# Adding a bias to rows in on-chip memory: four accumulating DMAs in place of four GpSimd additions

## The chip, the cores and the metric

The kernel runs on all 8 cores of one Trainium2 chip. Every core runs the same program on its own half of one of four sequences, and the cores exchange nothing. The metric is device time in microseconds of the slowest core. A core has these engines, each with its own queue of instructions: TensorE (PE; its weight loads are listed as PEld), VectorE (DVE), ScalarE (ACT), GpSimd (POOL) and SyncE (SP), which here only issues transfers. GpSimd can issue transfers too. All transfers run on the core's 16 DMA engines. Engines wait for each other through semaphores.

## The reference

On x of shape (4, 1024, 1024) and a context of shape (4, 1024, 512), in float32, three layers follow each other, each behind a layer norm and each added to its input:

- a recurrent mixer: `a = tanh(n(x) Wa + ba)`, `b = tanh(n(x) Wb + bb)`, `h = a h + b` along the sequence, then `x = x + n(x) + h Wout + bout`
- an attention whose weights come from the context alone: `x = x + n(x) softmax(q k)^T`
- a product with eight factor matrices: `mixed = sum over r of n(x) F_r`, then `x = x + mixed / sqrt(8) + bias`

The last line is the one that matters here. `bias` has 1024 values and is added to every row of x.

## The kernel before

A core holds its 512 rows as four tiles `rows[:, t, :]` of 128 rows by 1024 columns (`OWN = 4`, t from 0 to 3). They are updated in place by all three layers and stored at the end.

The eight factor matrices are summed first, as their products with the same rows can be taken at once. The sum is cut into two halves of 512 columns (h) and four pieces (a) of 256 input rows, 512 KB each. Two pieces, (0, 3) and (1, 0), are summed by accumulating DMAs that GpSimd issues (`add_factors`, line 336, 14 transfers). The other six pieces are summed on VectorE: SP loads a 512 KB addend into one of eleven places (`STAGE_OF`, line 82; `staged`, line 205), and `add_staged` (line 608) adds it. Then the piece is scaled and split into two halves of float16 (`high_factors` on ScalarE, line 498, and `low_factors` on VectorE, line 658), for which the largest value is needed: `factors_max` (line 486), `largest_spread` (lines 621 and 623), a transpose on TensorE (`spread_largest`, line 817) and `scale` (lines 629 to 639).

The last layer's products go by groups (`GROUPS`, line 50). Group 0 is the whole of the left 512 columns; groups 1 to 4 are the four pieces of the right ones. For each group g and tile t TensorE makes the product (`ffn`, line 724) in a bank of PSUM, and VectorE adds it to the rows: `result(t, g)`, line 669. A bank may be written again only when its last result was read; `BANKS` (line 66) gives the order in each of them. The product of tile 2 in group 1 (F21) follows the result of tile 3 in group 0 (F30), and F31 follows F01.

Every engine's order is written out by hand, and every engine works in that order. The end of GpSimd's is `mean(7)`, `deviation(15)` (the last layer norm of tile 3; its last step is `shift`, line 322), then `add_bias(0)` to `add_bias(3)`. `add_bias(t)` waits for the loaded copy of the bias (`fbias_all`, 128 equal rows, 512 KB, SP's line 274, issued behind all factor loads) and for `xn3_ready`, that is, until ScalarE has read tile t for the norm (line 364). VectorE's order there is `low_xn3(3)`, `largest_spread(4)`, one `add_staged`, `scale(4)`, `result(0, 0)`, `result(1, 0)`, `result(2, 0)`, `low_factors(1, 2)`, one `add_staged`, `result(3, 0)`, one `add_staged`, `result(0, 1)` and so on. Each result waits for its product and for `bias_added`. SP ends with the stores of the finished rows (line 283).

Of the kernel before, what the change touches and what calls it, by code (L numbers as in the profile page):

```python
# [22 lines left out]
P = 128  # L23
# [13 lines left out]
XT = FRONT + OWN  # L37
KD, KC, MT = D // P, C // P, T // P
F_HALVES, F_PIECES = D // HALF, 4
OWN_STAGES, STAGES = 4, 11  # L40
F_ROWS = KD // F_PIECES
BIAS_HI, BIAS_LO = S, S + 32
WOUT_ROWS = 112
# [44 lines left out]
def build_program():  # L88
# [15 lines left out]
    with ExitStack() as stack:  # L104
# [3 lines left out]
        def sem(name):  # L108
            return stack.enter_context(nc.semaphore(name))

        def sems(name, n):
# [30 lines left out]

        mix_hs = sb("mix_hs", [P, 2, OWN * P], F16)
        gate_a, gate_b = sb("gate_a", [S, HALF]), sb("gate_b", [S, HALF])
        fbias_all = sb("fbias_all", [P, D])
        ident = sb("ident", [P, P])
        ones = sb("ones", [P, P])
        w_spread = sb("w_spread", [P, P])
# [16 lines left out]

        ctx_loaded, x_loaded = sems("ctx_loaded", KC * SHARE), sems("x_loaded", XT)
        wqk_loaded, cols_loaded = sems("wqk_loaded", KC), sem("cols_loaded")
        wab_loaded, wout_loaded, fbias_loaded = sem("wab_loaded"), sem("wout_loaded"), sem("fbias_loaded")
        f_loaded = [sems(f"f_loaded{h}_", F_PIECES) for h in range(F_HALVES)]
        f_added = {piece: sem(f"f_added{piece[0]}_{piece[1]}") for piece in BY_DMA}  # L170
        stage_loaded, stage_added = sems("stage_loaded", STAGES), sem("stage_added")
# [20 lines left out]
            sem("gates_done"), sem("gates_ready"), sem("hs_ready"), sem("carry_ready"))  # L192
        mix_consts, hs_hi, hs_lo = sem("mix_consts"), sem("hs_hi"), sem("hs_lo")
        residual_ready, mixer_done, x1_ready = sem("residual_ready"), sem("mixer_done"), sem("x1_ready")
        attend_done, attend_read, x2_ready, bias_added = (
            sem("attend_done"), sem("attend_read"), sem("x2_ready"), sem("bias_added"))

        w_max = sems("w_max", MATRICES)
        w_spread_ready, w_all, w_step = sem("w_spread_ready"), sem("w_all"), sem("w_step")
# [43 lines left out]
        @block.sync  # L243
        def _(sp):
            for h in range(SHARE):
                for k in range(KC):
                    if h == 0:
                        sp.dma_start(wqkT[:, k, :, :], wqk_in[k]).then_inc(wqk_loaded[k], 16)  # L248
                    sp.dma_start(ctxT[:, h, k, :], ctx_in[h, k]).then_inc(ctx_loaded[h * KC + k], 16)  # L249
            with nc.allow_non_contiguous_dma(reason="four words for each partition"):  # L250
                sp.dma_start(cols[:, :], cols_in).then_inc(cols_loaded, 16)
            for i in range(FRONT):
                sp.dma_start(front[:, i, :], x_in[i]).then_inc(x_loaded[i], 16)  # L253
            sp.dma_start(wabT[:, :, :], wab_in).then_inc(wab_loaded, 16)
            sp.dma_start(woutT, wout_in).then_inc(wout_loaded, 16)
            for i in range(OWN):
                sp.dma_start(rows[:, i, :], x_in[FRONT + i]).then_inc(x_loaded[FRONT + i], 16)
            for h, a in BY_DMA:
                sp.dma_start(f_piece(h, a), f_in[h, a, 0]).then_inc(f_loaded[h][a], 16)
            for n, (h, a, r) in enumerate(BY_VECTOR):  # L260
                if r == 1:
                    sp.dma_start(f_piece(h, a), f_in[h, a, 0]).then_inc(f_loaded[h][a], 16)
                if uses_before(n):
                    sp.wait_ge(stage_added, uses_before(n)[-1] + 1)
                elif STAGE_OF[n] < 2:
                    sp.wait_ge(energy_done, MT)
                elif STAGE_OF[n] < 4:
                    sp.wait_ge(probs_turned, MT)
                elif STAGE_OF[n] == 4:
                    sp.wait_ge(gates_done, 2)  # L270
                elif STAGE_OF[n] < 7:
                    sp.wait_ge(xn1_turned, FRONT)
                sp.dma_start(staged(n), f_in[h, a, r]).then_inc(stage_loaded[STAGE_OF[n]], 16)
            sp.dma_start(fbias_all[:, :], fbias_in.partition_broadcast(P)).then_inc(fbias_loaded, 16)
            for g, (h, _, end) in enumerate(GROUPS):
                for t in range(OWN):
                    if end == F_PIECES:

                        parts = 2 if (t, g) == (OWN - 1, len(GROUPS) - 1) else 1
                        for part in range(parts):  # L280
                            at = slice(h * HALF + part * HALF // parts, h * HALF + (part + 1) * HALF // parts)
                            sp.wait_ge(out_ready, g * OWN + t + part + 1)
                            sp.dma_start(out[t][:, at], rows[:, t, at]).then_inc(stored, 16)
            sp.wait_ge(stored, 16 * (OWN * F_HALVES + 1))

        @block.gpsimd
        def _(gp):
            gp.memset(ident[:, :], 0.0).then_inc(pool_consts, 1)
            gp.memset(minus_half[:, :], -0.5).then_inc(pool_consts, 1)
            gp.wait_ge(pool_consts, 2)  # L290
            gp.affine_select(out=ident[:, :], in_=ident[:, :], compare_op=ALU.not_equal, fill=1.0, base=0,
                             pattern=[[-1, P]], channel_multiplier=1).then_inc(ident_ready, 1)

            def mean(n):

                totals = row_total[:, n, :]
                if n < OWN:
                    gp.wait_ge(x1_ready, n + 1)
                    gp.tensor_scalar(minus_mean[:, n:n + 1], totals[:, 0:1], -1.0 / D, None, ALU.mult)\
                      .then_inc(mean_ready, 1)  # L300
                else:
                    gp.wait_ge(attend_read, max(ATTENDS.index((n - OWN, h)) for h in range(2)) + 1)
                    gp.tensor_scalar(minus_mean[:, n:n + 1], totals[:, 0:1], totals[:, 1:2], -1.0 / D, ALU.add,  # L303
                                     ALU.mult).then_inc(mean_ready, 1)

            def deviation(n):
                if n < XT:
                    gp.wait_ge(ln_spread, n + 1)
                else:
                    gp.wait_ge(squares_ready, n - XT + 1)  # L310
                    gp.tensor_scalar(spread[:, n:n + 1], squares[:, n - XT:n - XT + 1], XN_SCALE ** -2 / D,  # L311
                                     EPS * XN_SCALE ** -2, ALU.mult, ALU.add).then_inc(square_spread, 1)
                    gp.wait_ge(square_spread, n - XT + 1)
                gp.tensor_tensor(rstd[:, n:n + 1], spread[:, n:n + 1], minus_half[:, :], ALU.pow).then_inc(ln_rstd, 1)  # L314
                gp.wait_ge(ln_rstd, n + 1)
                if FRONT <= n < XT:
                    gp.tensor_scalar(grown[:, n:n + 1], rstd[:, n:n + 1], 1.0, None, ALU.add).then_inc(ln_grown, 1)
                if n < XT:
                    gp.tensor_scalar(shift[:, n:n + 1], moments[:, n, 0:1], rstd[:, n:n + 1], -1.0, ALU.mult,
                                     ALU.mult).then_inc(ln_shift, 1)  # L320
                else:
                    gp.tensor_scalar(shift[:, n:n + 1], minus_mean[:, n - XT:n - XT + 1], rstd[:, n:n + 1], None,  # L322
                                     ALU.mult).then_inc(ln_shift, 1)


            issued = []

            def add_factors(count):
                for _ in range(count):
                    h, a = ORDER_BY_DMA[len(issued)]  # L330
                    r = 1 + issued.count((h, a))
                    if r == 1:
                        gp.wait_ge(f_loaded[h][a], 16)
                    else:
                        gp.wait_ge(f_added[h, a], 16 * (r - 1))
                    gp.dma_start(f_piece(h, a), f_in[h, a, r], accum_op=ALU.add).then_inc(f_added[h, a], 16)  # L336
                    issued.append((h, a))

            def add_bias(t):
                gp.wait_ge(fbias_loaded, 16)  # L340
                gp.wait_ge(xn3_ready, t + 1)
                gp.tensor_tensor(rows[:, t, :], rows[:, t, :], fbias_all[:, :], ALU.add).then_inc(bias_added, 1)

            deviation(0), deviation(1), deviation(2), deviation(3), deviation(4), deviation(5), deviation(6)
            deviation(7), add_factors(8), mean(0), mean(1), add_factors(1), deviation(8), deviation(9), add_factors(1)
            mean(2), mean(3), add_factors(1), deviation(10), deviation(11), add_factors(3), mean(4), deviation(12)
            mean(5), deviation(13), mean(6), deviation(14), mean(7), deviation(15), add_bias(0), add_bias(1)
            add_bias(2), add_bias(3)

# [166 lines left out]
        def _(dve):  # L516
# [144 lines left out]
            def result(t, g):  # L661
                h = GROUPS[g][0]
                at = slice(h * HALF, (h + 1) * HALF)
                dve.wait_ge(ffn_done, g * OWN + t + 1)
                dve.wait_ge(bias_added, t + 1)
                if GROUPS[g][1]:

                    dve.wait_ge(out_ready, (g - 1) * OWN + t + 1)
# [3 lines left out]
            def last_result(part):  # L672
                t, g = OWN - 1, len(GROUPS) - 1
                at = slice(part * HALF // 2, (part + 1) * HALF // 2)
                dve.wait_ge(ffn_done, g * OWN + t + 1 + part)
                dve.wait_ge(bias_added, t + 1)
                if GROUPS[g][1]:
                    dve.wait_ge(out_ready, (g - 1) * OWN + t + 1)
                row = rows[:, t, GROUPS[g][0] * HALF + at.start:GROUPS[g][0] * HALF + at.stop]
# [211 lines left out]
```

## Time and profile before

| | |
|---|---|
| Time, median of 3 runs | 193.93 us (191.86 to 204.55) |
| The profiled execution: time | 191.91 us |
| Its span on the slowest core (core 3) | 190.4 us |
| Spans of the 8 cores | 185.1 to 190.4 us |
| Busy: PE, DVE, ACT, POOL | 164.2, 141.7, 102.4, 52.4 us |
| Moved by DMA | 44.15 MB |

The span is from the first to the last instruction on the slowest core. Busy times are sums over the whole span; what an engine's wait costs is read from its place in the order of time. In a timeline a row that ends in `x3` merges three neighbours of one kind, its time runs from the start of the first to the end of the last, and what stands in brackets is how long the engine sat idle before and what released it.

### The profile page before, as it was taken

Reading aid. Unit: us, or ns where it says so; the run is one execution under the profiler, and the core shown is the slowest. Engines: PE = TensorE matmul, PEld = TensorE weight load, DVE = VectorE, ACT = ScalarE, POOL = GpSimd, SP = SyncE. Lnnn points to the kernel's source line nnn. Section 1 sums busy time; section 2 is a strip of 40 time slices with the busy share of each in tenths; the row PEclk is TensorE's granted clock in tenths of the full one; section 3 lists DMA queues with packets and bytes.
Section 4 is the critical chain, followed back from the end, with each engine's and each line's share of the span. In section 5 each row is a group of like instructions: output and inputs, shape, how many; then the busy total and the mean of one; then the engine's idle time right before and its main releaser. Section 6 shows DMA issues by size and latency. Waiting matters only on the chain.

```text
span 190.4 us, 2751 instructions; the slowest of 8 cores (185.1 to 190.4 us)
## 1 busy us (share of the span) xinstructions
PE 164.2 (86%) x718; PEld 84.1 (44%) x718; DVE 141.7 (74%) x217; ACT 102.4 (54%) x122; POOL 52.4 (28%) x77
## 2 busy tenths in 40 slices
PE   6999769777999877778598999999989699799992
PEld 6543454354444532344473445354534254333441
DVE  1006757664999979998099958899999759997843
ACT  0005897799997979594982087955216422002200
POOL 1001415601111122848201134005003999000000
PEclk9998889999998889999999999999999999999987
DMA  4989999999999999999999999999870000510015
GB/s 88 268 274 346 301 366 329 317 276 279 318 275 308 287 306 278 318 300 291 303 272 324 302 309 315 362 337 305 241 223 12 0 0 0 166 58 2 0 56 164
DMA packets 13966, 44.15 MB, mean 232 GB/s; under 512 B 1680, under 2 KB 2448, under 8 KB 13952
## 3 DMA queue, kind: packets, MB, share of 16 engines
q1 hardware_dynamic: 11936, 36.64, 57.9%
q0 software_dynamic: 2016, 7.34, 19.6%
q8 instruction: 6, 0.10, 0.2%
q14 instruction: 8, 0.07, 0.1%
HBM read 41.88 MB, written 2.10 MB: 231 GB/s over the span
## 4 chain that ended last, share of the span: by engine, by line
PE 29%; DMA 27%; issue 12%; DVE 10%; POOL 7%; ACT 7%; SPq 5%; DVEq 0%; POOLq 0%; ACTq 0%
PE ps L724 26%; DMA f_sum<-f_in 20%; DMA rows<-x_in 7%; POOL rstd L314 3%; DVE stats L526 3%; PE ps L718 3%; DVE f_sum L608 2%; ACT front L364 2%; SPq L249 2%; SPq L253 2%; POOL shift L322 2%; ACT f_first L498 1%; POOL spread L311 1%; POOL f_sum L336 1%; SPq L248 1%
## 5 line engine op out<-in xcount | busy, mean ns | idle before, releaser
L724 PE MATMUL ps<-pt_hi,turned_b 128*128 128x512 f16 x128 | 40.3, 379 | 2.1 <-DVE turned_b L575 1.2
L608 DVE TENSOR_TENSOR f_sum<-f_sum,stage 128x1024 f32<-128x1024 f32 x20 | 26.6, 1328 | 0.4
L724 PE MATMUL ps<-f_sum,turned_a 128*128 128x512 f16 (+1 forms) x102 | 22.9, 379 | 1.9 <-DVE rows L669 1.6
L724 PE MATMUL ps<-pt_lo,turned_b 128*128 128x512 f16 x64 | 24.3, 379 | 0.0
L336 POOL DMA_DIRECT2D f_sum<-f_in x14 | 12.4, 908 | 42.3 <-DMA f_sum<-f_in 39.5
L724 PE MATMUL ps<-f_first,turned_a 128*128 128x512 f16 x96 | 21.6, 379 | 0.7 <-DVE f_first L658 0.7
L724 PEld LDWEIGHTS ps<-pt_hi,turned_b 128*128 128x128 f16 x128 | 12.6, 98 | 16.5 <-issue 2.8
L314 POOL TENSOR_TENSOR rstd<-spread,minus_half 128x1 f32<-128x1 f32 x16 | 11.8, 738 | 25.4 <-DVE spread L533 24.2
L718 PE MATMUL ps<-ident,front 128*128 128x128 f32 x96 | 13.1, 285 | 4.7 <-ACT front L364 4.7
L757 PE MATMUL ps<-kT,qT 128*128 128x512 f32 x32 | 15.8, 628 | 1.6 <-DVE rows L570 1.6
L776 PE MATMUL ps<-turned_a,wabT 128*128 128x512 f32 x32 | 15.5, 608 | 1.7 <-ACT turned_a L432 1.7
L669 DVE SCALAR_TENSOR_TENSOR rows<-ps,w_s,rows 128x512 f32<-128x512 f32 x19 | 13.8, 747 | 3.6 <-PE ps L724 3.1
L724 PEld LDWEIGHTS ps<-f_sum,turned_a 128*128 128x128 f16 x102 | 9.7, 100 | 14.9 <-issue 7.4
L392 ACT ACTIVATE front<-rows,minus_mean 128x1024 f32<-128x1024 f32 x8 | 9.2, 1145 | 12.0 <-POOL minus_mean L303 10.9
L734 PE MATMUL ps<-turned_b,wqkT 128*128 128x512 f32 x32 | 15.6, 645 | 0.0
L364 ACT ACTIVATE front<-rows,shift,rstd 128x1024 f32<-128x1024 f32 x8 | 9.9, 1238 | 10.1 <-POOL shift L322 10.1
L718 PEld LDWEIGHTS ps<-ident,front 128*128 128x128 f32 x96 | 11.3, 146 | 9.1 <-issue 8.7
L526 DVE BATCH_NORM_STATS2 stats<-front 128x6 f32<-128x512 f32 x8 | 5.1, 685 | 13.6 <-DMA front<-x_in 13.6
L724 PEld LDWEIGHTS ps<-f_first,turned_a 128*128 128x128 f16 x96 | 9.3, 98 | 11.7 <-issue 1.2
L498 ACT ACTIVATE f_sum<-f_sum,w_s 128x1024 f16<-128x1024 f32 x4 | 4.6, 1148 | 18.4 <-DVE w_s L639 12.0
L486 ACT ACTIVATE woutT<-f_sum 128x1024 f32<-128x1024 f32 x8 | 8.4, 1053 | 10.8 <-DVE f_sum L608 10.6
L718 PE MATMUL ps<-ident,probs 128*128 128x128 f32 x64 | 8.8, 287 | 3.8 <-ACT probs L419 3.1
(88 smaller groups left out, 268.9 us busy)
## 6 DMA issues: line engine op xcount, KB each, us to landing
stage<-f_in SPq DMA_DIRECT2D x20, 512.0 KB, 12.5
f_sum<-f_in POOLq DMA_DIRECT2D x14, 512.0 KB, 9.2
front<-f_in SPq DMA_DIRECT2D x9, 512.0 KB, 12.0
f_sum<-f_in SPq DMA_DIRECT2D x8, 512.0 KB, 17.0
turned_b<-ctx_in SPq DMA_DIRECT2D x8, 256.0 KB, 6.2
front<-x_in SPq DMA_DIRECT2D x4, 512.0 KB, 9.8
rows<-x_in SPq DMA_DIRECT2D x4, 512.0 KB, 14.5
probs<-f_in SPq DMA_DIRECT2D x4, 512.0 KB, 9.4
```

The lines of the kernel that those rows point to most:

```text
L314: gp.tensor_tensor(rstd[:, n:n + 1], spread[:, n:n + 1], minus_half[:, :], ALU.pow).then_inc(ln_rstd, 1)
L336: gp.dma_start(f_piece(h, a), f_in[h, a, r], accum_op=ALU.add).then_inc(f_added[h, a], 16)
L364: return nc.scalar.activation(dst, src, ACT.Identity, bias=shift[:, n:n + 1], scale=rstd[:, n:n + 1])
L392: nc.scalar.activation(front[:, t % 2, :], rows[:, t, :], ACT.Square, bias=minus_mean[:, n:n + 1], accum_out=squares[:, n:n + 1]).then_inc ...
L526: V.bn_stats(stats[:, n, 6 * h:6 * h + 6], src[:, h * HALF:(h + 1) * HALF]).then_inc(ln_parts, 1)
L608: V.tensor_tensor(f_piece(h, a), f_piece(h, a), staged(n), ALU.add)\
L669: V.scalar_tensor_tensor(rows[:, t, at], bank(f"F{t}{g}"), w_s[:, FACTORS + g, 3:4], rows[:, t, at], ALU.mult, ALU.add).then_inc(out_ready, 1)
L718: last = nc.tensor.transpose(pair(event)[:, k * P:(k + 1) * P], src[:, k * P:(k + 1) * P], ident[:, :])
L724: done = mm(ps, stationary(a), moving(b), start=first and n == 0, stop=last and n == 2)
L734: last = mm(pair(f"Q{h}")[:, i * HALF:(i + 1) * HALF], wqkT[:, k, i, :], ctxT[:, h, k, :], start=k == 0, stop=k == KC - 1)
L757: last = mm(pair(f"E{m}")[:, h * HALF:(h + 1) * HALF], qT[:, m * P:(m + 1) * P], kT[:, h * HALF:(h + 1) * HALF], start=True, stop=True)
L776: done = mm(bank(f"G{g}"), wabT[:, k, :], xn1T[:, k, :], start=k == 0, stop=k == KD - 1)
```

## The change

`fbias_all`, its load and its semaphore are gone. In the place of each GpSimd addition GpSimd issues a DMA that reads the bias from device memory, the same 4 KB for each of the 128 partitions, and adds it into the tile `rows[:, t, :]`. Each of the four DMAs has its own semaphore, for which the results wait in place of the counter. The wait for `xn3_ready` and every engine's order stay. The space of the copy goes to a fifth buffer of `stage`, with a semaphore for a twelfth place; `STAGE_OF` is unchanged.

```diff
-OWN_STAGES, STAGES = 4, 11
+OWN_STAGES, STAGES = 5, 12
...
-        fbias_all = sb("fbias_all", [P, D])
...
-            sp.dma_start(fbias_all[:, :], fbias_in.partition_broadcast(P)).then_inc(fbias_loaded, 16)
...
             def add_bias(t):
-                gp.wait_ge(fbias_loaded, 16)
+
                 gp.wait_ge(xn3_ready, t + 1)
-                gp.tensor_tensor(rows[:, t, :], rows[:, t, :], fbias_all[:, :], ALU.add).then_inc(bias_added, 1)
+                gp.dma_start(rows[:, t, :], fbias_in.partition_broadcast(P), accum_op=ALU.add)\
+                  .then_inc(bias_added[t], 16)
...
-                dve.wait_ge(bias_added, t + 1)
+                dve.wait_ge(bias_added[t], 16)
```

The last pair of lines stands twice, in `result` and in `last_result`.

## Rows read from the trace of the kernel before

**Rows 1.** The chain of waits, 150 to 191 us: start, length, what.
```profile
157.05 2.20 issue
159.25 0.29 DVE w_most L629
...
166.05 1.46 PE ps L724 x6
```

**Rows 2.** VectorE's timeline, 150 to 176 us: start, length, line, operation, operands.
```profile
150.18 1.23 DVE L608 TENSOR_TENSOR f_sum<-f_sum,stage 128x1024 f32<-128x1024 f32 x1
...
155.61 0.41 DVE L623 TENSOR_SCALAR w_spread<-ones,w_most 128x128 f32<-128x128 f32 x1
155.94 3.38 DVE L608 TENSOR_TENSOR f_sum<-f_sum,stage 128x1024 f32<-128x1024 f32 x1
...
160.64 2.07 DVE L669 SCALAR_TENSOR_TENSOR rows<-ps,w_s,rows 128x512 f32<-128x512 f32 x3
162.63 1.27 DVE L658 SCALAR_TENSOR_TENSOR f_sum<-f_sum,w_s 128x1024 f16<-128x1024 f32 x1
163.82 1.22 DVE L608 TENSOR_TENSOR f_sum<-f_sum,stage 128x1024 f32<-128x1024 f32 x1
164.95 0.74 DVE L669 SCALAR_TENSOR_TENSOR rows<-ps,w_s,rows 128x512 f32<-128x512 f32 x1
...
173.42 0.29 DVE L623 TENSOR_SCALAR w_spread<-ones,w_most 128x128 f32<-128x128 f32 x1
```

**Rows 3.** Single lines, 608 and 342: count, shortest, median and longest in ns.
```profile
L608 DVE TENSOR_TENSOR f_sum<-f_sum,stage x20: 1212/1220/3381, 38.6 to 163.8; 128x1024 f32<-128x1024 f32 x20
...
L342 POOL TENSOR_TENSOR rows<-rows,fbias_all x4: 2336/2832/3414, 150.2 to 158.2; 128x1024 f32<-128x1024 f32 x4
```

**Rows 4.** GpSimd's timeline, from two stretches between 150 and 162 us.
```profile
150.21 8.02 POOL L342 TENSOR_TENSOR rows<-rows,fbias_all 128x1024 f32<-128x1024 f32 x3
...
155.90 5.63 POOL L342 TENSOR_TENSOR rows<-rows,fbias_all 128x1024 f32<-128x1024 f32 x2
```

**Rows 5.** TensorE's timeline, 156 to 172 us, and its table of waits, 150 to 191.
```profile
156.72 0.27 PE L817 MATMUL ps<-ident,w_spread 128*128 128x128 f32 x1
156.82 5.34 PE L724 MATMUL ps<-f_first,turned_a 128*128 128x512 f16 x24
162.00 2.75 PE L724 MATMUL ps<-f_sum,turned_a 128*128 128x512 f16 x12
166.05 1.46 PE L724 MATMUL ps<-f_sum,turned_a 128*128 128x512 f16 x6 [1.30 <-DVE rows L669]
...
PE ps L724 <- DVE rows L669: 1.6, 2, 1.3
```

**Rows 6.** SP's timeline of issues, 110 to 191 us.
```profile
161.46 26.57 SPq L283 DMA_DIRECT2D out<-rows  x9
```

**Rows 7.** ScalarE's timeline, 130 to 180 us.
```profile
150.34 1.24 ACT L364 ACTIVATE front<-rows,shift,rstd 128x1024 f32<-128x1024 f32 x1 [3.60 <-POOL shift L322]
```

**Rows 8.** Single lines, 336: issues of GpSimd's accumulating DMAs, in ns.
```profile
L336 POOL DMA_DIRECT2D f_sum<-f_in x14: 853/860/1187, 34.9 to 100.3; - x14
```

**Rows 9.** Windows: length, busy time by engine, TensorE's clock, DMA share, GB/s.
```profile
38.00:112.00 74.00, 62.06 (x278) 33.23 (x279) 60.61 (x74) 56.12 (x71) 20.66 (x31) 0.96 1.04 297
150.00:162.00 12.00, 10.20 (x52) 5.16 (x52) 8.55 (x15) 4.46 (x5) 11.53 (x5) 1.00 0.00 0
```

**Rows 10.** DMA queues: packets, MB, time of their packets as share of 16 engines.
```profile
q1 hardware_dynamic: 11936, 36.64, 57.9%
q0 software_dynamic: 2016, 7.34, 19.6%
```

**Rows 11.** Landings in us: line 336 (shortest, median, longest), then issues with KB each.
```profile
DMA to landing us min/median/max: 8.5/9.2/13.7
...
out<-rows SPq DMA_DIRECT2D x7, 256.0 KB, 3.0
...
fbias_all<-fbias_in SPq DMA_DIRECT2D x1, 512.0 KB, 6.2
```

More of the change, by code:

```diff
@@ L167, in build_program @@
         wqk_loaded, cols_loaded = sems("wqk_loaded", KC), sem("cols_loaded")
-        wab_loaded, wout_loaded, fbias_loaded = sem("wab_loaded"), sem("wout_loaded"), sem("fbias_loaded")
+        wab_loaded, wout_loaded = sem("wab_loaded"), sem("wout_loaded")
         f_loaded = [sems(f"f_loaded{h}_", F_PIECES) for h in range(F_HALVES)]
@@ L194, in build_program @@
         residual_ready, mixer_done, x1_ready = sem("residual_ready"), sem("mixer_done"), sem("x1_ready")
-        attend_done, attend_read, x2_ready, bias_added = (
-            sem("attend_done"), sem("attend_read"), sem("x2_ready"), sem("bias_added"))
+        attend_done, attend_read, x2_ready = sem("attend_done"), sem("attend_read"), sem("x2_ready")
+        bias_added = sems("bias_added", OWN)
         w_max = sems("w_max", MATRICES)
@@ L675, in last_result @@
                 dve.wait_ge(ffn_done, g * OWN + t + 1 + part)
-                dve.wait_ge(bias_added, t + 1)
+                dve.wait_ge(bias_added[t], 16)
                 if GROUPS[g][1]:
```

## The prediction

> **What bounds the kernel now.** The kernel takes 191.91 us in the profiled execution, of which 190.4 are span. I went from the whole to the place of the change. The chain of waits, in order of time, shows which engine sets the end: from 157.05 on an unexplained 2.20 us, at 159.25 VectorE's `scale(4)` and its results, and from 166.05 TensorE [rows 1]. VectorE's timeline shows what the 2.20 us are: one `add_staged` that starts at 155.94 and takes 3.38 us [rows 2], where twenty of the same form have a median of 1.22 [rows 3]. GpSimd's timeline names the cause: the third bias add starts at 155.90 and three of the four end by 158.23 [rows 4]. So VectorE's add sat 2.16 us and ran its 1.22 from about 158.1; the fourth bias add, started beside it, took the excess itself (the four take 2.34 to 3.41 us, [rows 3]). The two engines exclude each other here. The small `w_spread` operation just before shows the same, less: 0.41 us against 0.29 for its twin [rows 2].
>
> TensorE's timeline shows what VectorE's delay costs [rows 5]. At about 164.75 it has finished 12 products of group 1 and can go on only when `result(3,0)` has emptied the bank that tile 2 takes next; it stands 1.30 us. The table of waits has two such waits, 1.6 us in all, and no other for a result. From 166.05 on TensorE is the bound, so whatever moves `result(3,0)` moves the end nearly one for one.
>
> **The change, part by part.**
>
> *SP.* The load of the copy goes: it was the last of the loads, with nothing behind it on SP until the first store at 161.46 [rows 6], and its 512 KB came in after every factor piece. Zero. The fifth stage buffer is named by no entry of `STAGE_OF`: zero.
>
> *GpSimd's adds go.* VectorE gets back 2.16 us of the add and 0.12 of `w_spread`. It cannot use all: the largest value that follows needs TensorE's transpose, 156.72 plus 0.27 [rows 5], so `scale(4)` starts near 157.1 in place of 159.25: 2.15 us earlier. `result(0,0)` then wants to start at 160.64 - 2.15 = 158.5, and `result(3,0)`, if nothing else waits, at 162.8; the products that it reads end at 162.16, so that is allowed. ScalarE's `high_factors(1,2)` moves with the scale. Without a new wait this is worth TensorE's 1.6 us and no more, as TensorE is then the bound.
>
> *Four accumulating DMAs come.* All stand where the adds stood, the first at 150.2 [rows 4]. An issue takes 0.86 us in the median [rows 8], so the fourth begins near 152.8; its own wait (`xn3_ready` of tile 3) ends at 151.58 [rows 7]. Nothing is queued behind them on GpSimd. What is new is that the sum is ready only when the DMA lands.
>
> The trace has 14 accumulating DMAs of the same 512 KB on the same queue, all beside a full load: the engines are busy for the whole of 38 to 112 us and empty in 150 to 162 [rows 9]. Two numbers have to be taken out of them.
> - *Transfer.* Queue 0 moved 7.34 MB in 19.6% of 16 engines' span [rows 10]: 0.196 x 190.4 / 14 = 2.67 us with all engines for each. Queue 1 needs 0.579 x 190.4 / 36.64 x 0.524 = 1.58 us for a plain 512 KB, 0.79 for a 256 KB store. An accumulation costs 1.7 times a plain transfer. That is the lower end; sharing the engines packet for packet with queue 1 it is 2.67 + 1.58 = 4.25, the upper end. I take 2.67, as the engines are empty here.
> - *The rest, from issue to landing.* The fastest of the 14 landed after 8.5 us [rows 11]; less 4.25 of shared transfer leaves 4.25. The lower end is a store on empty engines, 3.0 - 0.79 = 2.2 us. I take 4.25, because its row is the same operation on the same queue.
>
> So the tiles land at 150.2 + 4.25 + 2.67 = 157.1, then 159.8, 162.5 and 165.1 as the four follow each other on the same engines. `result(0,0)` at 158.5 does not wait. `result(1,0)` waits until 159.8. The stores of these two results are issued by about 160.5 and take 0.79 us each of the same engines, so tile 2 lands near 164.1 and tile 3 near 166.7. `result(2,0)`, which wanted to start at 159.8, starts at 164.1. Behind it in VectorE's order stand `low_factors(1,2)` and one `add_staged`; by [rows 2] `result(3,0)` follows the start of `result(2,0)` by 0.66 + 1.19 + 1.13 = 2.98 us: 167.1, just behind the landing of tile 3. Before it was 164.95. The end moves by +2.1 us: the 2.15 that VectorE gets back are spent, and as much again.
>
> What it meets on the way: SP's stores of group 0 go later but have some 20 us; the last `add_staged`, ScalarE's maximum and `scale(5)` move by the same 2.1, and TensorE with them. TensorE has no later wait for a result that could take any of it back [rows 5].
>
> **Sum:** 191.9 + 2.1 = 194.0 us, +1.1%. The profiled execution is at the fast end of the runs shown (191.86 to 193.93, and one of 204.55), 1% under their median of 193.93.
>
> Could VectorE hold up the issues, as it holds up GpSimd's arithmetic? The 14 issues took 853 to 1187 ns beside a VectorE that was busy for 60.6 of 74 us [rows 8, 9]; the most that they show is 0.33 us over the median. An `add_staged` that starts at 150.18 for 1.23 us [rows 2] is all that could hold the first one; held to its end, every landing would come 1.2 us later, and the time would be 195.2. That stays inside the range.
>
> **The rivals.**
>
> *A. The rows are there in time.* If an accumulation on empty engines moved as fast as a plain load and its start cost what a store's does, the last tile would land at 150.2 + 2.2 + 4 x 1.58 + 1.6 for the stores = 160.3, no result would wait, and TensorE's 1.6 us would be the gain: 190.3 us. For it: the starts were never seen without load. Against it: 2.67 us is engine time, not waiting time. With the short start alone (2.2) and 2.67 each, tile 2 lands at 161.2 or later and tile 3 at 164.7, so `result(3,0)` gains 0.25 us only: 191.7. Such a rule stands in the Trainium skill (DMA: Bandwidth & Descriptors, Anatomy of one DMA — SWDGE (gpsimd) path): about 2.0 us fixed and bytes at 436 GB/s, 3.2 us for 512 KB. By it, as an estimate, the four would land 1.2 us apart between 153.4 and 157.0, and the time would be A's. The 8.5 us at the least here do not bear it out for accumulations. Chance 0.15.
>
> *B. Slower by over 2%.* All 128 rows of a bias DMA read the same 4 KB of memory, which no accumulation of before did. The one load that did took 6.2 us to land [rows 11]; less 2.2 of start and 1.58 of the load ahead of it, its transfer was 2.4 us, 0.85 over a plain one. Put on each accumulation that is 3.5 us; tile 3 then lands at 150.2 + 4.25 + 4 x 3.5 + 1.6 = 170.05, `result(3,0)` is 5.1 us late, and the time is 197.0. It passes 2% once a DMA takes 3.2 us of the engines: (164.95 + 3.9 - 1.6 - 154.45) / 4. Against it: the slow reads may hide under the accumulation, which is longer than they are. At the full 4.25 it would be 8.1 us and 200. Chance 0.20.
>
> *C. Nothing to see:* the landings happen to give `result(3,0)` its old place within 0.3 us. 191.9, chance 0.05. The forecast keeps 0.60.
>
> **How the numbers follow.** The forecast's own range is 191.7 (start 2.2) to 195.8, where B begins; it stays inside 2%, which is 3.9 us and about what a measurement of this kernel can tell from no change. The range is 190.3 to 197.2, from A to B's centre; half of B, about half of A and a run like the 204.55 stay out. Faster by over 2% would take 3.9 us where TensorE's waits for results are 1.6: 0.02. Same: the forecast, A, C and a little of B less that: 0.77. Slower: B and the worst of the forecast, 0.21.
>
> **What would show it.** Right: the `add_staged` behind `w_spread` takes 1.2 us; the DMAs land some 2.7 us apart, the first near 157; VectorE stands idle before `result(2,0)`, released by a DMA; TensorE's wait for `result(3,0)` grows from 1.30 to about 3.4. Wrong on the gain: that `add_staged` still takes over 3 us, or `scale(4)` doesn't start earlier. Wrong on the landings: VectorE's new idle time is near nothing (A), or tile 3 lands behind 168.9 (B).

## The result and the profile after

The changed kernel takes 196.36 us in the median of five runs (195.81 to 198.5), against 193.93 of before (five runs, 191.86 to 204.55). The ratio is 1.0163, its 95% interval 1.0103 to 1.0222: slower, by 1.0 to 2.2%, and whether by more than 2% stays unclear. The forecast was 194.0 us and +1.1%, its range 190.3 to 197.2.

The profiled execution took 195.81 us; its slowest core (core 2) spans 194.3 us, 3.9 more than before. The code has moved up by a line: L607 is `add_staged`, L668 `result`, L657 `low_factors`, L723 `ffn`, L816 `spread_largest`, L340 the new DMA. VectorE's timeline of after, to be held against [rows 2]:

```profile
155.62 1.22 DVE L607 TENSOR_TENSOR f_sum<-f_sum,stage 128x1024 f32<-128x1024 f32 x1
156.90 0.29 DVE L628 TENSOR_REDUCE w_most<-ps 128x1 f32<-128x128 f32 x1
...
158.30 1.41 DVE L668 SCALAR_TENSOR_TENSOR rows<-ps,w_s,rows 128x512 f32<-128x512 f32 x2
162.15 0.75 DVE L668 SCALAR_TENSOR_TENSOR rows<-ps,w_s,rows 128x512 f32<-128x512 f32 x1 [2.44 <-DMA rows<-fbias_in]
162.81 1.27 DVE L657 SCALAR_TENSOR_TENSOR f_sum<-f_sum,w_s 128x1024 f16<-128x1024 f32 x1
164.01 1.22 DVE L607 TENSOR_TENSOR f_sum<-f_sum,stage 128x1024 f32<-128x1024 f32 x1
166.75 0.75 DVE L668 SCALAR_TENSOR_TENSOR rows<-ps,w_s,rows 128x512 f32<-128x512 f32 x1 [1.52 <-DMA rows<-fbias_in]
```

The gain and its loss stand below each other. The `add_staged` of 3.38 us takes 1.22, and `scale(4)` starts at 156.90 where it started at 159.25. Two results follow at once, without a wait. Then VectorE stands idle twice, for the DMAs of tiles 2 and 3, and `result(3,0)` starts at 166.75: 1.8 us later than the 164.95 of before.

The DMAs themselves: line 340 by itself (count, shortest, median and longest issue in ns, first and last start), its landings, the queue's row of the page, and the chain of waits (start, length, what).

```profile
L340 POOL DMA_DIRECT2D rows<-fbias_in x4: 910/1371/1672, 150.0 to 151.9; - x4
...
DMA to landing us min/median/max: 6.1/9.5/14.7
```

```profile
q0 software_dynamic: 2592, 9.44, 26.1%
```

```profile
151.92 14.73 DMA rows<-fbias_in
...
166.75 0.76 DVE rows L668
...
167.85 9.42 PE ps L723 x30
```

The chain that ended at 159.25 with VectorE [rows 1] now runs through the fourth DMA, from its issue at 151.92 to its landing at 166.65. Queue 0 kept all engines busy for 0.261 x 194.3 = 50.7 us; less the 37.3 of before [rows 10], the four DMAs took 13.4, or 3.35 us each. The shortest landing, 6.1 us, less one such transfer leaves a start of about 2.75 us. Over the eight cores of this execution a DMA took 3.0 to 3.4 us in the same way, and the first one landed after 5.0 to 6.1 us.

TensorE's timeline of after, and its one wait for a result, as in [rows 5]:

```profile
161.81 3.12 PE L723 MATMUL ps<-f_sum,turned_a 128*128 128x512 f16 x12
167.85 11.09 PE L723 MATMUL ps<-f_sum,turned_a 128*128 128x512 f16 x36 [2.92 <-DVE rows L668]
178.78 0.27 PE L816 MATMUL ps<-ident,w_spread 128*128 128x128 f32 x1
178.89 11.09 PE L723 MATMUL ps<-f_sum,turned_a 128*128 128x512 f16 x54
```

TensorE goes on at 167.85 instead of 166.05 (+1.8). But the transpose for `w_spread`, which was at 174.90, is at 178.78 (+3.9): between the two TensorE lost another 2.1 us without any wait. The windows say why (length, busy time and instructions of PE, PEld, DVE, ACT and POOL, TensorE's granted clock, DMA share, GB/s); first after, then before:

```profile
156.00:160.00 4.00, 4.00 (x21) 1.91 (x19) 3.22 (x9) 1.15 (x1) 0.00 (x0) 1.00 1.06 189
160.00:164.00 4.00, 4.00 (x20) 1.74 (x18) 1.85 (x2) 0.00 (x0) 0.00 (x0) 0.94 1.08 134
164.00:168.00 4.00, 1.08 (x5) 0.32 (x4) 2.48 (x4) 0.00 (x0) 0.00 (x0) 0.81 0.79 235
168.00:174.00 6.00, 6.00 (x19) 2.08 (x18) 5.53 (x7) 0.98 (x2) 0.00 (x0) 0.63 0.13 46
...
179.00:191.00 12.00, 10.86 (x55) 4.88 (x52) 8.79 (x17) 1.15 (x1) 0.00 (x0) 1.00 0.15 57
```

```profile
168.00:175.00 7.00, 6.75 (x31) 2.66 (x29) 6.24 (x10) 1.15 (x2) 0.00 (x0) 1.00 0.01 4
175.00:187.00 12.00, 11.83 (x56) 5.34 (x54) 8.42 (x16) 1.15 (x1) 0.00 (x0) 0.91 0.12 44
```

Behind its wait TensorE ran 19 products in 6 us at a clock of 0.63, where before it ran 31 in 7 us at 1.00. Later after is the one with the full clock, and before has 0.91. So the last result moves from 187.14 to 190.22 (+3.1): 1.8 from the later `result(3,0)`, 2.1 from the clock (net of half a microsecond of small stops that before had there), 0.8 given back. The rest of the 3.9 us of span (0.8) lies behind the last result.

The other cores agree on the first part. Read from the records of each core, `result(3,0)` starts 14.6 us behind the start of ScalarE's last norm on all eight cores of before; after it is 15.1 to 17.4 us (middle 16.3, core 2 has 16.6). The clock differs more: all eight cores of after fall to 0.81 between 10 and 13.4 us behind that norm, before TensorE has stopped, and five of them (0, 2, 3, 4, 6) then run at 0.50 (the 1.2 GHz level, where 1.00 is 2.4 GHz) for 3.4 us behind the stop; TensorE stood 2.1 to 3.8 us on these five, 1.4 to 2.3 us on the other three. In before only cores 2 and 3 fall to 0.81, and 31 us behind the norm.

### The profile page after: what moved, and what is told of

Read it like the earlier page. It is cut to its first block, busy times and chain, and to the rows that moved or that the text cites. A ratio compares the mean times of both kernels' runs of the same rounds, so it can differ in the third digit from the quotient of the medians.

```text
span 194.3 us, 2746 instructions; the slowest of 8 cores (187.2 to 194.3 us)
## 1 busy us (share of the span) xinstructions
PE 167.1 (86%) x718; PEld 85.1 (44%) x718; DVE 139.8 (72%) x217; ACT 102.5 (53%) x122; POOL 44.6 (23%) x77
## 3 DMA queue, kind: packets, MB, share of 16 engines
q0 software_dynamic: 2592, 9.44, 26.1%
## 4 chain that ended last, share of the span: by engine, by line
DMA 34%; PE 27%; DVE 11%; issue 10%; SPq 5%; POOL 5%; ACT 4%; DVEq 0%; POOLq 0%; ACTq 0%
PE ps L723 25%; DMA f_sum<-f_in 19%; DMA rows<-x_in 8%; DMA rows<-fbias_in 8%; DVE stats L525 3%; DVE f_sum L607 2%; SPq L248 2%; POOL rstd L312 2%; PE ps L717 1%; SPq L252 1%; ACT f_first L497 1%; DVE neg_max L541 1%; POOL shift L320 1%; POOL spread L309 1%; ACT front L363 1%
## 5 line engine op out<-in xcount | busy, mean ns | idle before, releaser
L723 PE MATMUL ps<-pt_hi,turned_b 128*128 128x512 f16 x128 | 40.3, 379 | 2.1 <-DVE turned_b L574 1.2
L723 PE MATMUL ps<-f_sum,turned_a 128*128 128x512 f16 (+1 forms) x102 | 25.0, 403 | 3.2 <-DVE rows L668 2.9
L607 DVE TENSOR_TENSOR f_sum<-f_sum,stage 128x1024 f32<-128x1024 f32 x20 | 24.4, 1220 | 0.4
L723 PE MATMUL ps<-pt_lo,turned_b 128*128 128x512 f16 x64 | 24.3, 379 | 0.0
L723 PE MATMUL ps<-f_first,turned_a 128*128 128x512 f16 x96 | 21.6, 379 | 0.7 <-DVE f_first L657 0.7
L334 POOL DMA_DIRECT2D f_sum<-f_in x14 | 12.5, 913 | 41.4 <-DMA f_sum<-f_in 39.7
L668 DVE SCALAR_TENSOR_TENSOR rows<-ps,w_s,rows 128x512 f32<-128x512 f32 x19 | 14.0, 748 | 9.0 <-PE ps L723 4.8
L723 PEld LDWEIGHTS ps<-pt_hi,turned_b 128*128 128x128 f16 x128 | 12.6, 98 | 16.5 <-issue 2.8
L723 PEld LDWEIGHTS ps<-f_sum,turned_a 128*128 128x128 f16 x102 | 10.2, 104 | 17.8 <-issue 12.1
L312 POOL TENSOR_TENSOR rstd<-spread,minus_half 128x1 f32<-128x1 f32 x16 | 10.8, 677 | 27.1 <-DVE spread L532 25.9
L733 PE MATMUL ps<-turned_b,wqkT 128*128 128x512 f32 x32 | 16.6, 676 | 0.0
L717 PEld LDWEIGHTS ps<-ident,front 128*128 128x128 f32 x96 | 11.8, 150 | 10.0 <-issue 9.7
L485 ACT ACTIVATE woutT<-f_sum 128x1024 f32<-128x1024 f32 x8 | 8.4, 1054 | 14.7 <-DVE f_sum L607 14.5
L525 DVE BATCH_NORM_STATS2 stats<-front 128x6 f32<-128x512 f32 x8 | 5.1, 685 | 14.6 <-DMA front<-x_in 14.6
L391 ACT ACTIVATE front<-rows,minus_mean 128x1024 f32<-128x1024 f32 x8 | 9.2, 1145 | 11.9 <-POOL minus_mean L301 10.9
L723 PEld LDWEIGHTS ps<-f_first,turned_a 128*128 128x128 f16 x96 | 9.3, 98 | 11.7 <-issue 1.2
L607 DVE TENSOR_TENSOR f_sum<-f_sum,front 128x1024 f32<-128x1024 f32 x9 | 10.9, 1213 | 0.1
```

Of the source, the lines that this page charges most:

```text
L391: nc.scalar.activation(front[:, t % 2, :], rows[:, t, :], ACT.Square, bias=minus_mean[:, n:n + 1], accum_out=squares[:, n:n + 1]).then_inc ...
L525: V.bn_stats(stats[:, n, 6 * h:6 * h + 6], src[:, h * HALF:(h + 1) * HALF]).then_inc(ln_parts, 1)
L607: V.tensor_tensor(f_piece(h, a), f_piece(h, a), staged(n), ALU.add)\
L668: V.scalar_tensor_tensor(rows[:, t, at], bank(f"F{t}{g}"), w_s[:, FACTORS + g, 3:4], rows[:, t, at], ALU.mult, ALU.add).then_inc(out_ready, 1)
L717: last = nc.tensor.transpose(pair(event)[:, k * P:(k + 1) * P], src[:, k * P:(k + 1) * P], ident[:, :])
L723: done = mm(ps, stationary(a), moving(b), start=first and n == 0, stop=last and n == 2)
```

## Experiments

**The theories.** "Landings": GpSimd's additions had held VectorE, the change frees it, and the DMAs' landings take it back. The rivals: the transfers disturb TensorE by their mere running (its operands, its clock); and, inside the landings, the common 4 KB source or the DMAs' place in GpSimd's order sets how late they are.

The experiments ran on four chips. There most cores were granted a clock of about 0.81 from some 50 us on, whatever the kernel, and the kernel before took about 204 us. So each run says first what the change is worth where TensorE is slower; the cores that kept the full clock are told of one by one. Ratios are to the kernel before on the same chip; where none is given, the runs' clocks were too uneven for one.

Every execution lists the span and the mean granted clock of each core, so the cores that kept the full clock can be set against those of before on the same chip. The table has the mean span, in us, of the cores with a mean clock of 0.96 or more (in brackets their number); the rows are the experiments below.

| Kernel | Its full-clock cores | Those of before | Difference |
|---|---|---|---|
| No bias at all | 186.8 (10) | 189.0 (38) | -2.2 |
| The DMAs without their waits, on three chips | 187.4 (12), 186.5 (12), 186.7 (10) | 189.0 (38), 189.3 (38), 189.6 (34) | -1.6, -2.8, -2.9 |
| The change again | 191.6 (13) | 189.3 (38) | +2.3 |
| The first three DMAs earlier, on four chips | 187.1 (16), 187.1 (2), 187.6 (16), 187.5 (18) | 189.0 (38), 189.3 (38), 189.6 (34), 189.6 (18) | -1.9, -2.2, -2.0, -2.1 |
| Eight halves | 193.1 (8) | 189.6 (34) | +3.5 |
| The waits without the DMAs | 193.3 (8) | 189.3 (38) | +4.0 |

The noise of such a difference is about 1 us (two standard errors, over pairs of cores), 1.7 for the waits without the DMAs and 3 for the halves; for the one pair of 187.1 (2) it can't be given. A core whose stops pull its clock under 0.96 is left out, so the losses are, if anything, too small. The transfers alone cost nothing that shows, and the waits alone cost at least as much as the change.

### No bias at all

```diff
-            mean(5), deviation(13), mean(6), deviation(14), mean(7), deviation(15), add_bias(0), add_bias(1)
-            add_bias(2), add_bias(3)
+            mean(5), deviation(13), mean(6), deviation(14), mean(7), deviation(15)
...
-                dve.wait_ge(bias_added[t], 16)
```

> The changed kernel without any bias: nothing is added to the rows and no result waits for it, so VectorE has neither GpSimd's adds nor a landing against it. Theory 1 (the loss of the change is waiting: VectorE waits for landings, TensorE for VectorE, and TensorE's clock falls because it stood idle): scale(4) starts near 157, result(2,0) and result(3,0) wait for nothing, TensorE's 1.6 us of waits before group 1 go, no fall of the granted clock between 150 and 180 us; span about 188.8 where before has 190.4, ratio 0.992. Theory 2 (the transfers themselves pull the granted clock down to 0.81 at about 162 us): the same here, as there are no transfers. If the clock falls near 162 us here too, neither holds.

202.6 us, ratio 0.9898 (0.9859 to 0.9938). This is all that the four additions can cost there: 2.1 us of 204.6, with neither GpSimd's hold nor a wait. Its window (columns as above) shows a TensorE that never stops:

```profile
156.00:168.00 12.00, 12.00 (x52) 5.75 (x51) 6.93 (x12) 3.30 (x4) 2.26 (x2) 0.81 0.00 0
```

### The DMAs without their waits

The four DMAs run at the same place and add the bias into the attention weights, which are dead by then; the rows get no bias, and no result waits.

```diff
+            scratch = pt_hi[:, :, :].rearrange("p k t -> p (k t)").bitcast(F32).rearrange("p (t d) -> p t d", t=OWN)
...
+                gp.wait_ge(attend_done, len(ATTENDS))
                 gp.wait_ge(xn3_ready, t + 1)
-                gp.dma_start(rows[:, t, :], fbias_in.partition_broadcast(P), accum_op=ALU.add)\
+                gp.dma_start(scratch[:, t, :], fbias_in.partition_broadcast(P), accum_op=ALU.add)\
...
-                dve.wait_ge(bias_added[t], 16)
```

> The four accumulating DMAs stay in their place and size, but add the bias into memory that nobody reads any more (the attention weights), and no result waits for them; the rows get no bias. Theory 1 (waiting): as without a bias, TensorE has no wait for a result over 0.3 us, clock 1.0 until past 175 us, span about 188.8, ratio 0.992. Theory 2 (the transfers cost clock): the granted clock falls to 0.81 near 162 us although TensorE never waited, the span is about 2 us longer than without a bias, 190.8, ratio 1.00.

> The decoy again (the four DMAs run, into memory that nobody reads, no result waits, no bias in the rows), for a chip with the full clock. Theory 1 (waiting): TensorE waits for no result over 0.3 us, clock 1.0 from 72 to past 175 us, span 188.8, ratio 0.992. Theory 2 (the transfers cost clock): 0.81 from about 162 us for 5 us or more without any stop of TensorE ahead of it, span about 190.8, ratio 1.00.

> The decoy on another chip (two chips so far granted 0.81 from 35 to 50 us on to the end, so TensorE was the bound and the landings lay beside it). On full clock from 72 to 160 us: theory 1 (waiting) 188.8 us of span, ratio 0.992, clock 1.0 to past 175 us; theory 2 (the transfers cost clock) 0.81 near 162 us without a stop of TensorE, 190.8, ratio 1.00. On 0.81 throughout: 0.9985 again.

Medians of 202.99, 203.17 (ratio 0.9985, 0.9943 to 1.0027) and 203.12 us; one execution of the first run took 191.66, with all eight cores at 0.96 or more. The last run has the profile that decides, as cores 6 and 7 kept the full clock in it:

```profile
core 6: 187.4 us, clock 0.973
core 7: 188.7 us, clock 0.982
```

Core 7's timelines of VectorE and TensorE (here L671 is `result`, L725 `ffn`, L818 the transpose):

```profile
160.30 2.07 DVE L671 SCALAR_TENSOR_TENSOR rows<-ps,w_s,rows 128x512 f32<-128x512 f32 x3
...
164.62 0.74 DVE L671 SCALAR_TENSOR_TENSOR rows<-ps,w_s,rows 128x512 f32<-128x512 f32 x1
```

```profile
163.88 10.67 PE L725 MATMUL ps<-f_sum,turned_a 128*128 128x512 f16 x48
174.39 0.30 PE L818 MATMUL ps<-ident,w_spread 128*128 128x128 f32 x1
```

All 48 products run without a stop. The last norm starts at 152.13 on this core, so `result(3,0)` comes 12.5 us behind it (14.6 before) and the last result 33.6 us (185.77; on before's full-clock cores 36.0). The transfers by themselves take nothing: with them running, this core gains 2.4 us, and its clock stays at 1.00 up to the last result, on core 6 too. What costs the time in the changed kernel are the waits for them. The rival of the disturbed TensorE falls in its simple form.

### The change again

> The changed kernel once more, unaltered, so that it stands beside the experiments on one chip; the experiments before ran on a chip that granted TensorE 0.81 of its clock from 50 us to the end, whatever the kernel. Both theories: as measured, 1.016 of before with result(3,0) near 166.75 and TensorE 2.9 us idle before group 1's third product, if this chip grants the full clock from 72 to 160 us; if it grants 0.81 throughout, TensorE is later anyway, the landings are hidden, and the ratio is 1.000 within 0.4%.

204.01 against 204.08 us, ratio 0.9995 (0.9944 to 1.0046): on this chip the change costs the slowest core nothing, while its full-clock cores lose 2.3 us (table above). The slowest core's table of waits, TensorE's timeline, its landings and its queue:

```profile
DVE rows L668 <- DMA rows<-fbias_in: 0.7, 2, 0.6
```

```profile
166.54 6.47 PE L723 MATMUL ps<-f_first,turned_a 128*128 128x512 f16 x24
172.84 13.07 PE L723 MATMUL ps<-f_sum,turned_a 128*128 128x512 f16 x48
```

```profile
DMA to landing us min/median/max: 5.6/9.2/13.1
```

```profile
q0 software_dynamic: 2592, 9.44, 24.3%
```

At a clock of 0.81 the group of 24 products that precedes the results takes 6.47 us instead of 5.34, so the results are wanted later, while the DMAs land no later. VectorE waits 0.7 us in place of 4.0 (0.7 to 2.4 on the eight cores), and TensorE, on seven of the eight, for no result. The sums reach the rows nearly in time. It is the same change, and another engine's speed decides whether it costs anything.

### A source of 512 KB for each DMA

The rows get a tile of the input instead of the bias.

```diff
-                gp.dma_start(rows[:, t, :], fbias_in.partition_broadcast(P), accum_op=ALU.add)\
+                gp.dma_start(rows[:, t, :], x_in[FRONT + t], accum_op=ALU.add)\
```

> The four DMAs add tile t of x (512 KB of its own for each) in place of the 4 KB bias read 128 times; everything waits as in the changed kernel, the result is x added a second time and no bias. If the common source stretches the transfers (rival B of the prediction): landings 2.7 us apart in place of 2.6, 3.6 and 4.6, result(3,0) starts near 164 in place of 166.75. If it is the accumulation and the stores beside it: landings and result(3,0) as in the changed kernel within 0.5 us.

203.6 us, one run. Landings and queue:

```profile
DMA to landing us min/median/max: 6.4/9.2/11.9
```

```profile
q0 software_dynamic: 2592, 9.44, 24.2%
```

The last landing is 11.9 us, 1.2 shorter than with the common source in the run above, and core 4, the slowest of both runs, shows the least of it. Over all eight cores the last landing is 11.2 to 12.2 us here and 13.1 to 14.7 there; in the run without waits on the same chip as this one, with the common source, it is 12.4 to 15.4. From the first landing to the last the DMAs follow each other 2.7 us apart here and 3.5 there (means over the cores; on those of after 3.3 to 4.1, core 2 with 3.5). In the run above results wait for a DMA on every core, here on none. The engines' time hardly differs: 0.242 x 202.1 and 0.243 x 201.1 both give 48.9 us. The run without bias has 37.6 us for the other fourteen (18.7% of 201.3), so a bias DMA takes 2.8 us from either source. So reading the same 4 KB 128 times keeps the engines busy hardly longer, but it puts 0.8 us more between one landing and the next; with a source of its own for each DMA they come as the forecast had it, 2.67 us apart. Why the engines' time was 3.0 to 3.4 us in after stays open.

### The first three DMAs earlier

```diff
-            mean(5), deviation(13), mean(6), deviation(14), mean(7), deviation(15), add_bias(0), add_bias(1)
-            add_bias(2), add_bias(3)
+            mean(5), deviation(13), mean(6), deviation(14), add_bias(0), add_bias(1), add_bias(2)
+            mean(7), deviation(15), add_bias(3)
```

> The changed kernel with the bias DMAs of tiles 0 to 2 moved in GpSimd's order to just behind deviation(14), near 133 us, and only that of tile 3 left at the end. Theory 1 (waiting): tile 3 lands by about 155, no result waits, TensorE's waits go; span about 188.8, ratio 0.992, faster than both. Theory 2 (the transfers cost clock): one DMA in place of four near 150 us, so little or no fall at 162; 188.8 to 189.5. Against both: the three DMAs of 2.67 us beside the last factor loads delay VectorE's adds at 135 to 145 us; then the span is 190 or more.

> The bias DMAs of tiles 0 to 2 behind deviation(14), that of tile 3 last, for a chip with the full clock. Theory 1 (waiting): no result waits, span 188.8 to 189.5, ratio 0.992 to 0.996. Theory 2: four DMAs spread over 133 to 155 us leave the clock at 1.0 past 160; same time. Against both: three more DMAs beside the last factor loads hold up VectorE's adds at 135 to 148 us, and deviation(15) with them; 190.5 or more.

> The bias DMAs of tiles 0 to 2 behind deviation(14), tile 3's last, on another chip. On full clock: if waiting for landings is the loss, no result waits and the span is 188.8 to 189.5, ratio 0.992 to 0.996; if the transfers cost clock wherever they are, 190 to 191. On 0.81 throughout: 0.997 to 0.9985 again.

> The bias DMAs of tiles 0 to 2 behind deviation(14), tile 3's last, once more, for cores on full clock. There the decoy's two full-clock cores had result(3,0) 12.4 us behind the last norm (before: 14.6) and the last result 33.6 us behind it (before: 36.0 on cores that kept the full clock). If waiting for landings is the whole loss of the change, this kernel's full-clock cores show the same, 12.4 to 12.5 and 33.6 to 34.0, no fall of the clock there, ratio about 0.988 to 0.993. If the transfers cost something else, 35 or more. On 0.81 throughout: 14.7 and 40.4 again, ratio 0.997 to 0.9985.

Ratios 0.9985 (0.9935 to 1.0036), 0.9968 (0.9936 to 0.9999), 0.9983 (0.9954 to 1.0011) and 0.997 (0.9934 to 1.0006). All lie a little under the kernel before, by 0.3% at the most, and only one interval leaves out 1. In no profile did a core have the full clock through the whole stretch in which the DMAs land and the results follow, so no trace shows the waits of this order there. The spans do show its worth: the 52 full-clock cores of the four runs are 1.9 to 2.2 us shorter than those of before (table above), as much as without any bias. On full clock this order keeps the gain for which the change was made; the slowest core, at 0.81, hardly sees it.

### Eight halves, the left ones first

Group 0 reads only the left 512 columns, so eight DMAs of 256 KB were issued, the four left halves first, each with its own semaphore.

```diff
-                gp.dma_start(rows[:, t, :], fbias_in.partition_broadcast(P), accum_op=ALU.add)\
-                  .then_inc(bias_added[t], 16)
+                at = slice(h * HALF, (h + 1) * HALF)
+                gp.dma_start(rows[:, t, at], fbias_in[at].partition_broadcast(P), accum_op=ALU.add)\
+                  .then_inc(bias_added[h][t], 16)
```

> The four bias DMAs cut into eight of 256 KB, the left halves of all four tiles first; a result of group 0 waits only for the left half of its tile, one of groups 1 to 4 for the right. On full clock, by theory 1: an issue takes 0.9 to 1.7 us, so the left halves land near 153.5, 155, 156.5 and 158.5 and no result of group 0 waits; the right halves by 165, ahead of result(0,1) at 164.6 or just behind; span 188.8 to 190, ratio 0.992 to 0.998. By theory 2, the same traffic in the same place costs the clock near 162 us, about 190.8. On 0.81 throughout: 0.997 to 1.000.

206.4 us, ratio 1.0121 (1.0074 to 1.0168): slower, where the whole DMAs cost the slowest core nothing. On core 2, which had the full clock, the waits, the landings and TensorE's timeline:

```profile
DVE rows L668 <- DMA rows<-fbias_in: 8.5, 5, 3.0
PE ps L723 <- DVE rows L668: 7.2, 3, 3.1
```

```profile
DMA to landing us min/median/max: 6.5/15.0/23.5
```

```profile
167.65 5.42 PE L723 MATMUL ps<-f_sum,turned_a 128*128 128x512 f16 x18 [3.10 <-DVE rows L668]
175.36 1.46 PE L723 MATMUL ps<-f_sum,turned_a 128*128 128x512 f16 x6 [2.29 <-DVE rows L668]
178.66 2.77 PE L723 MATMUL ps<-f_sum,turned_a 128*128 128x512 f16 x12 [1.84 <-DVE rows L668]
```

A half is no half of the work. `result(2,0)` and `result(3,0)` start at 163.56 and 166.55 on this core, where after has 162.15 and 166.75 with its last norm at the same time; and the right halves land up to 23.5 us after their issue, so VectorE waits five times in place of two and TensorE stops three times in place of once. The four full-clock cores of this execution are far apart: the last result comes 42.9, 41.1, 36.8 and 34.3 us behind the last norm on cores 2 to 5 (36.0 on before's), and on core 5, where the landings took 4.1 to 14.9 us, VectorE waits 0.2 us only. Why the landings differ so much between cores stays open. The page of this run gives queue 0 57.3 us (27.9% of 205.2); less 37.6 that is 2.5 us for each half against 2.8 to 3.35 for a whole. Queue 0 counts 144 packets for each DMA in both: 3168 - 2016 for eight, 2592 - 2016 for four.

### The waits without the DMAs

The results wait for memsets of GpSimd on the dead attention weights, timed so that tiles 2 and 3 come late; no DMA, no bias.

```diff
+                for columns in ((4096,), (4096,), (4096, 2048), (4096, 1024))[t]:
...
+                    gp.memset(scratch[:, 0:columns], 0.0).then_inc(pause, 1)
...
-                dve.wait_ge(bias_added[t], 16)
+                dve.wait_ge(pause, (1, 2, 4, 6)[t])
```

> The reverse of the decoy: no bias DMA and no bias, but the results wait as late as they do in the changed kernel, for a row of GpSimd memsets into memory that nobody reads any more (about 3.4, 6.8, 11.9 and 16.2 us behind 150, an estimate from a 128 by 128 memset of 0.20 us). Theory 1 (waiting): result(3,0) starts as late as the memsets end, near 166.5, TensorE stops for nearly 3 us, the clock falls to 0.5 behind that stop, and the span is that of the changed kernel, 193 to 194.5. Theory 2: the same stop, but no 0.81 near 162 us; the span is 1 to 2 us shorter than the changed kernel's, about 192.

204.55 us. The waits and two lines of VectorE's timeline (L629 is `w_spread`, L614 `add_staged`), both beside memsets:

```profile
DVE rows L675 <- POOL pt_hi L347: 3.1, 2, 1.6
...
PE ps L730 <- DVE rows L675: 0.8, 1, 0.8
```

```profile
164.28 1.09 DVE L629 TENSOR_SCALAR w_spread<-ones,w_most 128x128 f32<-128x128 f32 x1
164.49 1.22 DVE L614 TENSOR_TENSOR f_sum<-f_sum,stage 128x1024 f32<-128x1024 f32 x1
```

Late results stop TensorE without any transfer. At 0.81 the stop was 0.8 us, so this profile can't show what a stop of 3 us does. But eight cores of two other executions kept the full clock, and they are 4.0 us longer than those of before (table above): the waits are enough for the loss, without a transfer. `result(3,0)` starts 17.3 us behind the last norm in this profile, at the late end of the 15.1 to 17.4 of after. The run also shows what held VectorE: not GpSimd at work as such. Beside a memset the same `add_staged` takes its 1.22 us; beside an addition it took 3.38 [rows 2]. The Trainium skill (SBUF — State Buffer, Who interferes with whom) has this: a VectorE instruction with two inputs from on-chip memory contends with a GpSimd instruction that reads there, not with one that only writes. The trace agrees. `w_spread`, which has one such tile as input, was held beside the memset: 1.09 us against 0.29.

## Why the forecast held, and where its steps missed

**GpSimd's additions go: right.** `add_staged` was to take 1.2 us and took 1.22; `scale(4)` was expected near 157.1 and came at 156.90; `result(0,0)` at 158.30 for 158.5.

**What that is worth without new waits: too small.** The forecast gave it TensorE's 1.6 us. The full-clock cores of the run without waits gain 2.4. Before's TensorE is idle for 1.9 us in the stretch of those products, of which 1.6 stand in [rows 5] as waits for results; and its 37 products there are busy for 8.8 us between the stops, against 8.3 for as many without a stop.

**The landings: the right place from two wrong terms.** The start was taken as 4.25 us, from the fastest landing under load; it is about 2.75, near the lower end of 2.2. The transfer was taken as 2.67 us, the page's mean of fourteen; it was 3.35. So 150.0 + 2.75 + 4 x 3.35 = 166.15, which leaves half a microsecond for the stores in between, not the 1.6 of the forecast. The landings themselves, from 156.1 to 166.65, come 3.5 us apart. With sources of their own they come 2.7 apart, so the transfer was short by what the common source adds, the reason that the forecast had given to rival B. Tile 3 was expected at 166.7 and landed at 166.65: the three errors cancelled, which is luck. In the middle they did not. `result(1,0)` was to wait until 159.8 and did not wait; `result(2,0)` was expected at 164.1 and started at 162.15. For `result(3,0)` the forecast named VectorE's own work as the last to be ready, just behind the landing; VectorE was ready 1.52 us earlier, and it was the landing. 166.75 against 167.1, +1.8 us against +2.1.

**"The end moves one for one": the step that failed.** TensorE's wait became 2.92 us (forecast 3.4), and up to 167.85 the sum holds. Then the clock took 2.1 us more, and the forecast had kept it at the 1.00 of [rows 9]. Part of it follows the stop: 0.50 for 3.4 us on the five cores named, and on cores 2 and 3 of the run with halves (on core 2 behind the stop of 3.10 us), while core 7 of the run without waits neither stops nor falls. Cores 4 and 5 of the run with halves, with the full clock and stops of 0.7 us at the most, do not fall to 0.50 before their last product. The fall to 0.81 ahead of the stop is another matter. It is not the transfers alone (cores 6 and 7 without waits had them and kept 1.00) and not the waits alone (core 2 of the run with halves waited longer and saw no 0.81). What brings it stays open. What each of the two is worth can be read from the cores of after, from the end of TensorE's stop to the transpose: core 5, with neither behind its stop, takes 8.84 us (before 8.85); core 4, with the 0.50 alone, 9.85; core 1, with the 0.81 alone, 9.83; core 2, with both, 10.93. So about half of the 2.1 us follows the stop and belongs to the change; whether the other half does, no run shows.

**The rivals.** A (rows in time, 190.3) had the start nearly right and the transfer wrong. The formula of the Trainium skill (DMA: Bandwidth & Descriptors, Anatomy of one DMA — SWDGE (gpsimd) path), as an estimate 3.2 us for 512 KB, met landings of 4.9 us and more on all cores. On the chips at 0.81 its outcome appeared all the same, nearly no waiting of TensorE, but because the results were wanted later. B (slower by over 2%) was to decide from 3.2 us for each DMA; 3.35 was measured, and what kept `result(3,0)` from B's 170.05 is above all the shorter start (1.5 us) and the stores (1.1). Its reason, the common source, did not show in the engines' time (2.8 us from either), but it did in the landings: 0.8 us more between one and the next, where B had 0.85. VectorE did not hold up the issues: the first, at 150.00, was issued beside an `add_staged` that starts at 149.98, and the four take 3.59 us in all, 0.15 more than forecast.

## What to carry to other kernels

Taking an addition away from a compute engine and giving it to a DMA trades the engine's time for a landing time: four such DMAs in a row, issued where the additions stood, were ready 6 us behind the first issue and almost 17 behind it for the last, and their order decides which consumer pays. So count the landings against the moment at which each sum is wanted, and issue them as soon as the rows are free, which kept the gain on the full-clock cores here; halves made it worse on most cores, as a half costs most of a whole. A small source that every partition reads again lands later than a large one read once: 3.5 against 2.7 us apart. And look at more cores than the slowest: here it hid what the change, and the earlier order, were worth on the others. A stop of TensorE may be followed by a lower clock, so price it from a stretch behind a stop, and expect another answer on a chip that grants less.

## What the hardware showed beside this

- **The 0.81 is granted by pairs of cores.** In the run without waits cores 6 and 7 had 0.97 to 0.98 and the other two cores of their die 0.84; in the run with halves cores 2 to 5 had over 0.96 and the other four about 0.84, and in before's profiled execution cores 2 and 3 alone fell at the end. The Trainium skill (TensorE: Matmul & The Clock Gate, Part 1: The HAM clock gate) tells of a peak-current limit of 13/16 for a whole die. The value agrees with the 0.81; here the cores of a die did not move together. It is worth some 13 us: in the run without waits the cores at 0.84 to 0.85 span 201.0 to 201.7 us, the other two 187.4 and 188.7.
- **The first of four accumulating DMAs of 512 KB lands 4.9 to 7.3 us after its issue**, on engines that are empty (all cores of the runs with four at that place). One costs 2.8 to 3.4 us of all sixteen where a plain one costs 1.58 by [rows 10].
- **GpSimd's issues stretch in a row:** 0.91 us the shortest of four, 1.67 the longest, and up to 3.07 among eight. They overlap: the four take 3.59 us together.
